# Fused token layer: the order of tap building, sine waves and transfers is shifted around two stages

## What was changed

`TAPS` moves pairs 6 and 10 one step later. The waves of a group are cut in two parts, put before and after the rounding of the next tile; at step 4 the pair's product and its eviction come after that rounding, and `turns(1)` comes before `build(2)`. The refinement of the reciprocal square root (`newton`) has one operation less, and two less in the first phase. In the joint, `up_load(1)` to `up_load(3)` are issued later, and at tile T1 + 1 the refinement comes ahead of the transpose.

```diff
--- before.py
+++ after.py
@@ -237,8 +237,12 @@
 
         KU = 2
 
-        TAPS = {3: (0, 1), 4: (2,), 5: (3,), 6: (4,), 7: (5, 6), 8: (7,), 9: (8,), 10: (9, 10), 11: (11,),
+        TAPS = {3: (0, 1), 4: (2,), 5: (3,), 6: (4,), 7: (5,), 8: (6, 7), 9: (8,), 10: (9,), 11: (10, 11),
                 12: (12,), 13: (13,), 14: (14,), 15: (15,)}
+
+        WAVES = {4: 1, 7: 2, 10: 3}
+
+        EARLY = 4
 
         DIRECT = (0,)
 
@@ -441,13 +445,12 @@
             up_load(0)
             store_mid(T1 - 1)
             hop(T1 + 2)
-            up_load(1)
             nat2(T1 + 4)
             hop(T1 + 3)
-            up_load(2)
+            up_load(1)
             hop(T1 + 4)
             store_out(T1)
-            up_load(3)
+            up_load(2)
             for g in range(T1 + 2, TILES + 1):
                 if g + 3 < TILES:
                     nat2(g + 3)
@@ -455,6 +458,8 @@
                     store_last(g - 1)
                 else:
                     store_out(g - 1)
+                if g == T1 + 2:
+                    up_load(3)
                 if g + 3 < TILES:
                     hop(g + 3)
             for s in range(NH):
@@ -819,13 +824,18 @@
                     up_hi(2)
                     normal(T1)
                     up_hi(3)
-                more = [q // QB + 1 for q in TAPS.get(g, ()) if q % QB == 2 and q // QB + 1 < NM]
-                for m in more:
-                    waves(m)
-                for q in TAPS.get(g, ())[0:1]:
-                    taps_out(q)
+                if g in WAVES:
+                    waves(WAVES[g], second=False)
+                if g != EARLY:
+                    for q in TAPS.get(g, ())[0:1]:
+                        taps_out(q)
                 if g + 1 < T1:
                     hi_tile1(g + 1)
+                if g == EARLY:
+                    for q in TAPS[g]:
+                        taps_out(q)
+                if g in WAVES:
+                    waves(WAVES[g], first=False)
                 if g == T1 - 4:
                     shared_hi2()
                     for j in range(KC):
@@ -984,14 +994,18 @@
                 s = lambda j: sc[:, f, j:j + 1]
                 dve.wait_ge(st_ok[t // T1], t % T1 + 1)
                 V.reciprocal(s(3), s(2))
-                then(V.tensor_scalar(s(4), s(1), 1.0 / D, EPS, ALU.mult, ALU.add))
+                then(V.tensor_scalar(s(4), s(1), -0.5 / D, -0.5 * EPS, ALU.mult, ALU.add))
                 then(V.tensor_scalar(s(4), s(4), s(3), s(3), ALU.mult, ALU.mult))
-                then(V.tensor_scalar(s(4), s(4), -0.5, 1.5, ALU.mult, ALU.add))
-                then(V.tensor_scalar(s(5), s(4), s(3), None, ALU.mult))
-                V.tensor_scalar(s(6), s(0), s(5), None, ALU.mult).then_inc(rs_ok[t // T1], 1)
+                last = V.tensor_scalar(s(5), s(4), 1.5, s(3), ALU.add, ALU.mult)
+                if t >= T1:
+
+                    then(last)
+                    last = V.tensor_scalar(s(6), s(0), s(5), None, ALU.mult)
+                last.then_inc(rs_ok[t // T1], 1)
 
             def add_rows1(t):
                 dve.wait_ge(gemm_ok, t + 1)
+                dve.wait_ge(rs_ok[0], t + 1)
                 V.scalar_tensor_tensor(h_t[t % NH][:, :], acc[t % 2][:, :], sc[:, t % 8, 5:6], h_t[t % NH][:, :],
                                        ALU.mult, ALU.add).then_inc(acc_free, 1)
 
@@ -1155,9 +1169,9 @@
                     factors(1)
                     lo_tile1(4)
                     sums(1)
+                    turns(1)
                     build(2)
-                    turns(1)
-                if g == 4:
+                if g == EARLY:
                     factors(3)
                     lo_tile1(5)
                     sums(3)
@@ -1243,13 +1257,13 @@
                                         dst[rows, 0:RANK].bitcast(F32), ALU.subtract).then_inc(axl_ok, 1)
                 if g + 1 < TILES:
                     lo_tile2(g + 1)
-                if g == T1:
+                if g < T1 + 2:
                     newton(g + 3)
                 if g + 2 < TILES:
                     transposed(g + 2)
                 if g > T1:
                     add_rows2(g - 1)
-                if T1 < g and g + 3 < TILES:
+                if T1 + 1 < g and g + 3 < TILES:
                     newton(g + 3)
 
         @block.tensor
@@ -1451,7 +1465,7 @@
                         ins.then_inc(gemm_ok, 1)
 
                     if g <= T1 - 5:
-                        if k == 2:
+                        if k == (5 if g == EARLY else 2):
                             for q in TAPS.get(g, ())[0:1]:
                                 tap_products(q)
                         if k == 4:
```

## What the kernel has to compute

```python
V = jnp.exp(dtA[:, :, None] * ell)                  # 128 x 64 modes, 1024 lags
K = 2.0 * jnp.einsum('chn,hnl->chl', Cc, V).real    # (16, 128, 1024)
h = jnp.concatenate([K, txt], axis=1)               # (16, 160, 1024)
w_masked = weight * elem_mask                       # 32 x 32 blocks, 0 or 1
h = h + jnp.einsum('bsk,nk->bsn', layernorm(h), w_masked)
z = layernorm(h)
base = jnp.matmul(z, kernel) + bias
delta = B_eff @ (A_eff @ z) + B_shared @ (A_shared @ z)   # low rank, gated per sample
h = h + base + delta
```

## Baseline

| what | value |
| --- | --- |
| median time | 634.04 us |
| profiled execution | 631.6 us, span 629.8 us |
| TensorE matmul busy | 573.1 us (91%) |
| VectorE busy | 406.4 us (65%) |
| ScalarE busy | 300.1 us (48%) |
| mean duration of a main matmul (L1317) | 387 ns |
| mean granted TensorE clock | 0.967 |
| granted clock, 370 to 420 us | 0.93 |

### Its profile

The page is one execution under the profiler, slowest core; times in us unless marked ns, Lnnn a source line. Parts: engine busy times, 40 slices in busy tenths (PEclk is TensorE's granted clock), DMA queues, the critical chain, the costliest instruction groups (busy, mean ns, idle before and its releaser), DMA issues.

```text
span 629.8 us, 8311 instructions
## 1 busy us (share of the span) xinstructions
PE 573.1 (91%) x3174; PEld 492.6 (78%) x3174; DVE 406.4 (65%) x680; ACT 300.1 (48%) x511; POOL 89.3 (14%) x127
## 2 busy tenths in 40 slices
PE   0699998599899899999989999689899999999996
PEld 0687787488688688888865788578799999999996
DVE  7985889699899898635257884254345544644622
ACT  1759425736735733345666873153333443543310
POOL 5650053023124111124100000000000000000000
PEclk9789999699899899999999999989899999999999
DMA  8840123332532535489515595433344345345211
GB/s 320 299 125 2 67 68 107 113 115 67 169 123 76 163 112 161 133 289 291 191 48 133 145 249 115 139 89 101 124 129 140 122 134 145 102 143 148 79 68 67
DMA packets 52661, 85.16 MB, mean 135 GB/s; under 512 B 5147, under 2 KB 38299, under 8 KB 52494
## 3 DMA queue, kind: packets, MB, share of 16 engines
q1 hardware_dynamic: 50414, 80.44, 41.9%
q10 hardware_dynamic: 2208, 4.19, 1.9%
HBM read 42.67 MB, written 31.47 MB: 118 GB/s over the span
## 4 chain that ended last, share of the span: by engine, by line
PE 54%; DVE 24%; ACT 9%; DMA 8%; issue 3%; SPq 2%; DVEq 0%; ACTq 0%
PE acc L1317 13%; PE acc L1319 13%; PE acc L1318 13%; DMA out_dram<-h_t 3%; DMA q_t<-d_t 3%; PE side L1342 2%; PE tp L1317 2%; PE tp L1318 2%; PE tp L1319 2%; DVE rtmp L1039 2%; ACT wave L683 2%; DVE dT L968 2%; SPq L342 2%; DVE right L1039 2%; DVE h_t L995 2%
## 5 line engine op out<-in xcount | busy, mean ns | idle before, releaser
L1317 PE MATMUL acc<-w_hi,d_hi 128*128 128x512 f32 (+2 forms) x640 | 248.0, 387 | 17.7 <-DVE d_lo L945 13.2
L1319 PE MATMUL acc<-w_hi,d_lo 128*128 128x512 f32 (+2 forms) x640 | 239.1, 374 | 0.0
L1318 PE MATMUL acc<-w_lo,d_hi 128*128 128x512 f32 (+2 forms) x640 | 238.8, 373 | 0.0
L1317 PEld LDWEIGHTS acc<-w_hi,d_hi 128*128 128x128 f32 x640 | 122.9, 192 | 38.9 <-DVE d_lo L945 15.7
L1319 PEld LDWEIGHTS acc<-w_hi,d_lo 128*128 128x128 f32 x640 | 122.6, 192 | 21.2
L1318 PEld LDWEIGHTS acc<-w_lo,d_hi 128*128 128x128 f32 x640 | 123.1, 192 | 11.2
L968 DVE STREAM_TRANSPOSE dT<-q_t 128x1024 f32<-128x1024 f32 x20 | 45.7, 2285 | 62.8 <-DMA q_t<-d_t 62.8
L660 ACT ACTIVATE spare<-h_t 128x1024 f32<-128x1024 f32 x18 | 19.1, 1061 | 98.0 <-DMA h_t<-mid_x 98.0
L712 ACT ACTIVATE kst<-side 128x512 f32<-128x512 f32 x32 | 18.8, 598 | 63.5 <-PE side L1342 63.4
L571 POOL TENSOR_TENSOR ltmp<-c_im,lead 128x1024 f32<-128x1024 f32 x12 | 24.7, 2055 | 168.0 <-DVE left L1063 168.0
L1317 PE MATMUL tp<-w_hi,d_hi 128*128 128x256 f32 x160 | 45.2, 282 | 0.0
(11 more groups left out here) (188 smaller groups left out, 843.1 us busy)
## 6 DMA issues: line engine op xcount, KB each, us to landing
q_t<-d_t SPq DMA_DIRECT2D x80, 128.0 KB, 3.5
out_dram<-h_t SPq DMA_DIRECT2D x19, 512.0 KB, 2.7
taps<-kst SPq DMA_DIRECT2D x16, 512.0 KB, 3.2
h_t<-taps SPq DMA_DIRECT2D x16, 512.0 KB, 4.1
mid_x<-h_t SPq DMA_DIRECT2D x16, 512.0 KB, 4.8
h_t<-mid_x SPq DMA_DIRECT2D x16, 512.0 KB, 4.1
m_nat<-in_L_attn_mask_dram SPq DMA_DIRECT2D x8, 512.0 KB, 6.6
w_nat<-in_L_attn_weight_dram SPq DMA_DIRECT2D x8, 512.0 KB, 5.2
```

What stands on the lines that cost most here:

```text
L1317: mm(dst, l_hi, r_hi, start=start, stop=False)
L1318: mm(dst, l_hi, r_lo, start=False, stop=False)
L1319: return mm(dst, l_lo, r_hi, start=False, stop=stop)
```

## A guess before measuring

TensorE was taken to bound the kernel, busy 573.1 of 629.8 us, with only its idle time movable. First phase 7 us plus joint 7 us made 14 us less: 620 us, 611 to 630 for eight cases in ten.

## Measured

Change in run time: -1.6%.

The changed kernel takes 623.32 us, the median of 4 runs (622.95 to 624.10), against 633.44 us (632.45 to 634.09) for the kernel before: a ratio of 0.9843, 95% interval 0.9825 to 0.9862, or 10.1 us less. Its profiled execution took 622.95 us with a span of 620.9 us.

A forecast was written before the change was run, and what follows sets the result against it.

The forecast's parts named there:

- two waits: TensorE's idle time: 13.2 us on the next tile's rounding residue and 8.6 us on the first transposed low-rank rows.
- one clause in the joint: Joint: refinement ahead of the transpose, named with the later table load as letting the store start some 6 us earlier.
- The wait at tile 5: First phase: ScalarE stops being last, VectorE then is; of TensorE's 6.33 us wait 5 us go, about 1.5 us stay.
- the 1.5 us counted for the clock: Behind tile 5's wait: matmuls at 0.63 instead of 0.387 us cost about 3 us more; half of that counted.
- Together 7 us: First phase's total: 5 us of tile 5's wait, half of about 3 us of clock, 1 us of smaller waits.
- 1 us of smaller waits: First phase, same group: smaller waits mostly stay because VectorE has hardly a gap in steps with two pairs; 1 us gained.
- I see the store start some 6 us earlier: Joint: later table load and refinement ahead of the transpose start the store earlier, easing the 8.6 us wait; 6 us counted.
- 1 us of clock: Joint: 1 us counted for clock, beside the 6 us from the earlier store.
- The strongest way to the other side: Moved pair meets VectorE already full, late residues stall TensorE at tiles 6, 9, 12, last table load delays a hop: 637 us.
- The 637 us: Kernel time forecast if the strongest way to the other side came about; chance of slower given as 0.07.

## Review

### Why the prediction was right, and where its reasons were not

Forecast were 620 us, faster, in a range of 611 to 630 us; the kernel took 623.32 us after 633.44. The direction and the two places, the first phase and the joint between the phases, were right. The reasons were only partly so, and that the time came within 3.3 us is in part luck: a term left out of the sum stood in for one that did not come. The forecast began from two waits that it called most of TensorE's idle time; they are 21.8 us of 56.7 us.

**The main cause.** Two thirds of the gain come from the refinement of the reciprocal square root on VectorE: shorter, and ahead of the transpose in the joint. The kernel before with these two edits alone took 627.61 us against 634.29 us, 6.7 us less; the changed kernel without them took 631.40 us, 2.9 us less. In the trace with these edits alone the joint gave 4.8 us and the first phase about 1 us. (Such a gain is how much earlier VectorE starts the last addition of a tile's result than in the trace of the kernel before: up to tile 17 for the first phase, between tiles 19 and 22 for the joint.) The forecast gave the refinement one clause in the joint and nothing in the first phase.

**The wait at tile 5, counted at 5 us with 1.5 us left.** The forecast was that TensorE's wait for the residue of tile 5 shrinks, because ScalarE's rounding of that tile no longer stands behind all of the sine waves, so that ScalarE stops being the engine that comes last. This step failed. The 6.33 us wait at tile 5 did vanish, but a wait of 5.65 us opened at tile 6, with the same slow matmuls behind it (0.63 us each), so the 1.5 us counted for the clock did not come either. I followed ScalarE's rounded half to tile 5 and stopped there. The second part of the waves and the statistics of tile 4 still had to run on ScalarE, which was occupied from 100.3 to 119.4 us but for some 2.4 us of gaps, and VectorE needs those statistics and waves before it can make the residue of tile 6: it sat 5.66 us for the statistics, so ScalarE still came last. What was won at tile 4's addition is 2.8 us (120.27 instead of 123.11 us), not 5. Where the credit went was wrong too: with the waves in one piece again the kernel took 622.63 us, no slower than with the cut, and the wait at tile 6 was 2.79 us. With the input of the waves late again it took 625.35 us, 2.0 us more by the medians and 1.3 by the ratios, but in its trace only 0.6 us of the difference stood at tile 17. The wait at tile 5 stayed away in both, 0.66 us with the late input and none with the waves in one piece; the third edit there, which puts the pair's product and eviction behind the rounding, was not undone by itself.

Of that occupied time three pieces are table loads of 1.28 us, between statistics, exponential and sine. The Trainium skill ("ScalarE: Activation LUTs", What ACT_TABLE_LOAD costs) gives about 1283 ns for the load and another 1380 ns of drain for a switch; the trace agrees on the load and shows no such gap here, since a load at 100.31 us is followed by work at 101.60 us; here the measurement decides.

**The shorter refinement was left out of the sum.** In the first phase it takes 0.25 us less per tile (from 1.12 us, 106.72 to 107.84 us, to 0.87 us, 180.88 to 181.75 us). I took it for something hidden behind TensorE. But VectorE is busy for 126 of 140 us there, and every tile pays: with the long refinement put back VectorE's addition of tile 11 came 2.2 us earlier than in the kernel before, instead of 5.0 us, and the kernel took 626.93 us, 3.6 us more (2.8 by the ratios). Past tile 12 TensorE sets the pace and caps what VectorE had won, so that 1.1 us of this remains at tile 17 of that trace.

**"Together 7 us" in the first phase.** The three terms, 5 us of wait, 1.5 us of clock and 1 us of smaller waits, come to 7.5 us and not 7. The trace shows 3.7 us at tile 17, by the start of VectorE's addition there. The scatter of this figure is about a microsecond: three traces whose code is the same up to there (the changed kernel, the refinement put back behind the transpose, the loads put back in their old order) show 3.7, 3.7 and 4.3 us.

**"I see the store start some 6 us earlier", with 6 us and 1 us of clock counted in the joint.** The mechanism was right and its size was off. The store of tile 20 starts 11.15 us earlier, 7.5 us net of the first phase's 3.7, and TensorE's wait fell from 8.6 to 2.4 us. The clock came back too: 0.97 instead of 0.93 of full speed in 370 to 420 us. Of all this 4.3 us arrive at tile 22, and they stay won, as the forecast said: the gain is 8.0 us at tile 22 and 8.9 us at tile 39. The rest was given back at the hop of tile 25, its transfer ahead of the transpose, whose last piece took 6.98 us instead of 3.45: the last table load now stands right before it in SyncE's order. The forecast had named this delay among the ways to the other side and put it at nothing in the sum. In the three traces with the old order of loads on whose chain this hop lies it took 3.45 to 3.83 us, in those with the new order 5.59 to 7.05 us. The Trainium skill ("DMA: Bandwidth & Descriptors", Queues, rings and completion order) says that each DMA engine consumes the descriptors of a queue in ring order; the trace agrees with a hop held up by the load issued before it, but does not show single descriptors.

**Which part of the joint's change did it.** I named the later loads and the earlier refinement together. The refinement's place is the one: in the seven kernels that have it ahead of the transpose the joint's wait is 1.7 to 2.8 us and the joint gives 3.4 to 4.8 us; in the two that have it behind, 6.8 and 8.1 us, and 0.9 and 1.6 us. With that place alone undone it took 625.51 us, 2.2 us more by the medians and 1.2 by the ratios. With the loads alone in their old order the kernel took 623.93 us. The reason is in VectorE's order: before, the refinement of tile 24 stood behind a transpose that sat 4.88 us for its hop, and the normalised tile, the next hop and the store, issued in one order, all waited behind that.

**The strongest way to the other side**, new waits at tiles 6, 9 and 12, did come about: 5.65, 2.59 and 2.58 us. It did not turn the result because they replace the waits of before instead of adding to them (11.8 us of residue waits after 13.2). The reason given for them, the pairs moved one step later, was not theirs at tile 6: with the pairs at their old steps that wait was 5.65 us too. The 637 us had no sum behind them.

**What stays open.** Between tiles 17 and 19 five of the ten traces lose 1.5 to 1.6 us where nothing was edited. In these five the granted clock of 325 to 362 us is 0.95, in the other five 1.00, so this loss is one of the clock. TensorE's wait of 1.6 to 2.1 us in this stretch, for a sum of VectorE into `w_raw`, stands in traces of either kind, and what decides is open; single parts can't be told apart below some 1.5 us. With this loss added back, an estimate from these traces, the gain at tile 39 is 6.1 us with the refinement's edits alone and 2.3 us with all the rest, beside 8.9 us in the changed kernel. Undoing one part at a time sums to 8.7 us by the medians and to 3.4 us by the ratios; the two halves (6.7 and 2.9 us) are the firmer numbers. What carries the 2.9 us of the rest is not shown.

### What to carry to other kernels

When a wait ends, follow the engine that released it to its next obligation: the same work, only reordered, will hold the next tile. On an in-order engine, work that others wait for goes ahead of an instruction that itself waits for a transfer; that one swap was worth more here than all the reordering of transfers. And where a helper engine is busy for 90% of a stretch, a quarter of a microsecond in every step is a term of the sum, even if another engine is the nominal limit.

### What the runs showed of the hardware that I had not expected

- The store of 512 KB in the joint, with a table load issued right behind it, took 10.5 to 10.6 us in every kernel, whichever load it was; the profile's median for stores to the output in the changed kernel is 2.7 us. The table load is not shown to be the reason: in every kernel a later store, with a hop and no table load issued behind it, took 9.8 to 10.2 us as well. In the changed kernel's chain:

```profile
428.89 10.05 DMA out_dram<-h_t
```

- VectorE's operations of one shape take 1.2 us in some places and up to 2.9 us in others, within one build of a pair. Its timeline in the kernel before, with GpSimd's:

```profile
139.14 1.54 DVE L1039 TENSOR_TENSOR right<-wave 128x1024 f32<-128x1024 f32 x1
140.60 2.08 DVE L1039 TENSOR_TENSOR rtmp<-wave 128x1024 f32<-128x1024 f32 x1
...
143.12 2.90 POOL L503 TENSOR_TENSOR decay<-modes,etab 128x1024 f32<-128x1024 f32 x1
144.17 2.93 DVE L1060 TENSOR_TENSOR right<-right,rtmp 128x1024 f32<-128x1024 f32 x1
147.02 1.21 DVE L1063 TENSOR_TENSOR left<-left,ltmp 128x1024 f32<-128x1024 f32 x1
```

Two sums of the same shape take 2.93 and 1.21 us, one behind the other; GpSimd works beside the first and not beside the second. In this trace and in that of the changed kernel all slow operations of this kind (over 1.4 us, 13 in each) overlap GpSimd's work, but some that overlap it take 1.2 us. Whether it is the cause was not tried.
